# An NNMF convolution and three layers on one core: another order of VectorE's work in the factor loop, and other orders and banks in the layers' last 11 steps

### What is the reference?

```python
def body(i, h):                                   # 25 times
    recon = conv_transpose2d(h, w, padding, groups)
    ratio = x / (recon + EPS)
    h = h * conv2d(ratio, w, padding, groups)
    h = h / (h.sum(axis=1, keepdims=True) + EPS)  # sum over the channels
    return h
...
x = x + nnmf_conv2d(relu(x_norm), w_nnmf)
xl = xl + (gelu(layernorm(xl) @ w1 + b1) @ w2 + b2)
t = t + attention(layernorm(t))                   # linear: no softmax
t = t + ffn(layernorm(t))                         # products in fp8, sums rounded to fp16
```

### What does the change do?

In the factor loop VectorE's step did the first half's product of image s-1 (L670) and then the norm of image s-2 (L675, L678, L682); now the norm stands first. In the layers the steps 40 to 50 get a loop of their own on TensorE, VectorE and ScalarE, with the same stages in other orders; there APPLY writes bank 0 and RESTORE bank 1, where before both wrote OUT's bank 6. Steps 0 to 39 keep their order; the stages became functions.

```diff
             if st.again(0) is not None:
                 inverse_times_x(st, 0)
                 inverse_times_x(st, 1)
-            if (task := st.task(LAG_CONV)) is not None:
-                n, _, q = task
-                dve.wait_ge(S["update_ready"], 2 * q + 1)
-                dve.tensor_tensor(half(h[0:CORE, n], 0), bank_half(UPDATE, 0), half(h[0:CORE, n], 0), ALU.mult)\
-                    .then_inc(S["first_u_ready"], 1)
             if (task := st.task(LAG_SUM)) is not None:
                 ...
                 dve.tensor_tensor(h[0:CORE, n], over_groups(sums), h[0:CORE, n], ALU.mult).then_inc(S["h_ready"], 1)
+            if (task := st.task(LAG_CONV)) is not None:
+                n, _, q = task
+                dve.wait_ge(S["update_ready"], 2 * q + 1)
+                dve.tensor_tensor(half(h[0:CORE, n], 0), bank_half(UPDATE, 0), half(h[0:CORE, n], 0), ALU.mult)\
+                    .then_inc(S["first_u_ready"], 1)
...
+TAIL = ALL_CHUNKS + A_VK + 1
...
+        APPLY_BANKS, RESTORE_BANKS = (OUT_BANK, 0), (OUT_BANK, 1)
+        def apply_rows(c):
+            return psum[0:FULL, APPLY_BANKS[c + B_APPLY >= TAIL], 0:CHUNK]
+        def restored_rows(c):
+            return psum[0:WIDE, RESTORE_BANKS[c + B_RESTORE >= TAIL], 0:CHUNK]
...
 # ScalarE
-                    for step in range(STEPS):
+                    for step in range(TAIL):
+                        round_out(step)
...
+                        f_std(step)
+                        round_hidden(step)
+                        f_square(step)
...
+                    for step in range(TAIL, STEPS):
+                        f_std(step)
+                        f_square(step)
+                        round_hidden(step)
+                        round_out(step)
...
 # TensorE (steps below TAIL: f_variance, f_out, ..., apply, f_hidden, ..., restore, ...)
-                            take(OUT_BANK, S["attn_added"], c + 1)
+                        take(APPLY_BANKS[step >= TAIL], S["attn_added"], c + 1)
...
-                            take(OUT_BANK, S["f_added"], c + 1)
+                        take(RESTORE_BANKS[step >= TAIL], S["f_added"], c + 1)
...
+                    for step in range(TAIL, STEPS):
+                        f_variance(step)
+                        apply(step)
+                        f_hidden(step)
+                        f_out(step)
+                        restore(step)
...
 # VectorE (steps below TAIL: ..., f_bias, attention_added, feed_forward_added, feed_forward_norm, ..., relu, ...)
+                    for step in range(TAIL, STEPS):
+                        attention_added(step)
+                        feed_forward_norm(step)
+                        relu(step)
+                        f_bias(step)
+                        feed_forward_added(step)
```

More of the change, by code:

```diff
@@ L991, in std, with round_out, f_std, round_hidden @@
                     act.activation(std0_sq[:, n, b], std0[:, n, b], ACT.Square).then_inc(LN[n]["std0_sq"], 1)
+                def round_out(step):
+                    if (task := chunk(step, B_OUT)) is not None:
+                        c, b = task, task % 2
+                        act.wait_ge(S["f_out"], c + 1)
+                        act.activation(o16[:, b], psum[0:WIDE, OUT_BANK, 0:CHUNK], ACT.Copy).then_inc(S["f_o16"], 1)
+                def f_std(step):
+                    if (task := chunk(step, B_VAR)) is not None:
+                        std(FFN, task)
+                def round_hidden(step):
+                    if (task := chunk(step, B_HIDDEN)) is not None:
+                        c, b = task, task % 2
+                        act.wait_ge(S["f_hidden"], c + 1)
+                        act.activation(y16[:, b], psum[0:2 * TILE, H_BANK:H_BANK + TILES, 0:CHUNK], ACT.Copy)\
+                            .then_inc(S["f_y16"], 1)
+                def f_square(step):
+                    if (task := chunk(step, B_APPLY)) is not None:
+                        squared(FFN, task, attn_at, S["attn_added"])
                 def steps():
                     log_exp_tables = False
-                    for step in range(STEPS):
[L996 to L1000, removed]
+                    for step in range(TAIL):
+                        round_out(step)
                         stds = any(chunk(step, stage) is not None for stage in (B_VAR, A_VAR, A_VAR2))
@@ L1058, in _ @@
                 pe.wait_ge(centring_ready, 3)
-                def steps():
[L1061 to L1077, removed]
+                reader = {}
@@ new lines, in take, with var @@
+                def take(bank, done, count):
+                    if bank in reader:
+                        pe.wait_ge(*reader[bank])
+                    reader[bank] = (done, count)
+                def var(n, task):
+                    c, b = task, task % 2
+                    pe.wait_ge(LN[n]["square"], c + 1)
+                    take(VAR_BANK + n, LN[n]["newton"], c + 1)
+                    pe.matmul(psum[0:WIDE, VAR_BANK + n, 0:CHUNK], pair_ones[:], square[:, n, b], start=True, stop=True)\
+                        .then_inc(LN[n]["var"], 1)
@@ new lines, in f_variance, with f_out @@
+                def f_variance(step):
+                    if (task := chunk(step, B_VAR)) is not None:
+                        var(FFN, task)
+                def f_out(step):
+                    if (task := chunk(step, B_OUT)) is not None:
+                        c, b = task, task % 2
+                        pe.wait_ge(prepared, PREPARED)
+                        pe.wait_ge(S["f_act"], c + 1)
+                        take(OUT_BANK, S["f_o16"], c + 1)
+                        for m in range(TILES):
+                            last = pe.matmul(psum[0:WIDE, OUT_BANK, 0:CHUNK], f2[:, m, :], act8[:, b, m],
+                                             start=(m == 0), stop=(m == TILES - 1))
+                        last.then_inc(S["f_out"], 1)
@@ new lines, in apply @@
+                def apply(step):
+                    if (task := chunk(step, B_APPLY)) is not None:
+                        c, b = task, task % 2
+                        pair = c // CHUNKS
+                        if c % CHUNKS == 0:
+                            pe.wait_ge(S["mix_copied"], 2 * pair + 2)
+                        take(APPLY_BANKS[step >= TAIL], S["attn_added"], c + 1)
+                        pe.matmul(apply_rows(c), mix[:, pair % 2], normed[:, c % RING], start=True, stop=True)\
+                            .then_inc(S["applied"], 1)
@@ new lines, in f_hidden @@
+                def f_hidden(step):
+                    if (task := chunk(step, B_HIDDEN)) is not None:
+                        c, b = task, task % 2
+                        pe.wait_ge(prepared, PREPARED)
+                        pe.wait_ge(LN[FFN]["normed"], c + 1)
+                        for m in range(TILES):
+                            take(H_BANK + m, S["f_y16"], c + 1)
+                        for m in range(TILES):
+                            last = pe.matmul(psum[0:2 * TILE, H_BANK + m, 0:CHUNK], f1[:, m, :], quant[:, b],
+                                             start=True, stop=True)
+                        last.then_inc(S["f_hidden"], 1)
@@ L1078, in steps, with restore @@
+                def restore(step):
+                    if (task := chunk(step, B_RESTORE)) is not None:
+                        c, b = task, task % 2
+                        take(RESTORE_BANKS[step >= TAIL], S["f_added"], c + 1)
+                        pe.matmul(restored_rows(c), restoring[:], attn_at(c), start=True, stop=True)\
+                            .then_inc(S["restored"], 1)
+                def steps():
+                    for step in range(TAIL):
                         if step == A_HIDDEN:
@@ L1095, in steps @@
                             pe.matmul(psum[0:WIDE, VK_BANK, KW], vk[:], w_ff[:], start=True, stop=True).then_inc(S["kw"], 1)
[L1096 to L1101, removed]
-                            take(OUT_BANK, S["attn_added"], c + 1)
[L1103 to L1115, removed]
+                        apply(step)
+                        f_hidden(step)
                         if (task := chunk(step, A_VAR2)) is not None:
                             var(ATTN, task)
-                        if (task := chunk(step, B_RESTORE)) is not None:
-                            c, b = task, task % 2
-                            take(OUT_BANK, S["f_added"], c + 1)
-                            pe.matmul(psum[0:WIDE, OUT_BANK, 0:CHUNK], restoring[:], attn_at(c), start=True, stop=True)\
-                                .then_inc(S["restored"], 1)
+                        restore(step)
                         if (task := chunk(step, A_CENTRE)) is not None:
@@ L1258, in _, with f_bias, attention_added @@
                 centring_matrix()
+                def f_bias(step):
+                    if (task := chunk(step, B_OUT)) is not None:
+                        c, b = task, task % 2
+                        dve.wait_ge(S["f_o16"], c + 1)
```

(52 more changed lines are left out.)

### Where does the old version spend its time?

The page is one execution under the profiler, slowest core; times in us unless marked ns, Lnnn a source line. Parts: engine busy times, 40 slices in busy tenths (PEclk is TensorE's granted clock), DMA queues, the critical chain, the costliest instruction groups (busy, mean ns, idle before and its releaser), DMA issues. The chain is left out here.

```text
span 3408.2 us, 48382 instructions
## 1 busy us (share of the span) xinstructions
PE 3223.5 (95%) x16286; PEld 2607.2 (76%) x16286; DVE 2768.5 (81%) x3432; ACT 2178.6 (64%) x3018; POOL 1779.2 (52%) x1194
## 2 busy tenths in 40 slices
PE   6899999999999999999999999999999996898876
PEld 3688888888888888888888888888888885455542
DVE  4788888888888888888888888888888886557764
ACT  4556666666666666666666666666666663788863
POOL 4555555555555555555555555555555554343320
PEclk9999999999999999999999999999999998899996
DMA  5111111111111111111111111111111113211000
GB/s 121 15 19 19 20 18 18 18 18 18 19 18 20 18 18 18 18 19 19 19 19 18 18 18 18 19 19 19 19 18 18 18 30 71 38 29 36 15 15 22
DMA packets 99122, 80.80 MB, mean 24 GB/s; under 512 B 43702, under 2 KB 98302, under 8 KB 99070
## 3 DMA queue, kind: packets, MB, share of 16 engines
q1 hardware_dynamic: 90814, 79.77, 14.9%
q10 hardware_dynamic: 8256, 0.38, 0.2%
HBM read 19.85 MB, written 14.49 MB: 10 GB/s over the span
## 5 line engine op out<-in xcount | busy, mean ns | idle before, releaser
L312 POOL TENSOR_TENSOR ratio_lo<-ratio,ratio_hi 120x784 fp32r<-120x784 f32 x400 | 688.8, 1743 | 696.0 <-ACT ratio_hi L505 696.0
L327 POOL TENSOR_TENSOR h_lo<-h,h_hi 120x784 fp32r<-120x784 f32 x384 | 660.0, 1738 | 493.5 <-ACT h_hi L546 493.5
L108 PE MATMUL banks<-ratio_hi,taps_hi 120*96 120x392 f32 x2400 | 835.8, 348 | 21.4 <-issue 9.9
L108 PE MATMUL banks<-h_hi,taps_hi 120*96 120x392 f32 x2316 | 816.2, 352 | 18.1 <-DVE h L682 3.8
L108 PE MATMUL banks<-ratio_lo,taps_hi 120*96 120x392 f32 x2400 | 833.1, 347 | 0.0
L108 PE MATMUL banks<-ratio_hi,taps_lo 120*96 120x392 f32 x2400 | 831.5, 346 | 0.0
L108 PE MATMUL banks<-h_lo,taps_hi 120*96 120x392 f32 x2316 | 800.7, 346 | 0.0
L108 PE MATMUL banks<-h_hi,taps_lo 120*96 120x392 f32 x2316 | 797.3, 344 | 0.0
L505 ACT ACTIVATE ratio_hi<-ratio 120x784 fp32r<-120x784 f32 x400 | 322.0, 852 | 712.4 <-DMA ratio<-ratio 708.3
L591 DVE SCALAR_TENSOR_TENSOR banks<-banks,rinv 96x784 f32<-96x784 f32 x384 | 375.8, 979 | 242.8 <-ACT rinv L486 242.8
L108 PEld LDWEIGHTS banks<-h_hi,taps_hi 120*96 120x96 f32 x2316 | 372.6, 161 | 134.1 <-DVE h L682 86.8
(11 more groups left out here) (186 smaller groups left out, 3748.6 us busy)
## 6 DMA issues: line engine op xcount, KB each, us to landing
ratio<-ratio SPq DMA_DIRECT2D x400, 63.0 KB
h<-h SPq DMA_DIRECT2D x384, 63.0 KB
xn<-x_scratch SPq DMA_DIRECT2D x32, 147.0 KB
h_scratch<-h SPq DMA_DIRECT2D x64, 73.5 KB
h_in<-h_scratch SPq DMA_DIRECT2D x16, 294.0 KB, 6.1
out<-result SPq DMA_DIRECT2D x16, 294.0 KB, 3.9
x_in<-in_x SPq DMA_DIRECT2D x16, 168.0 KB, 5.1
x_scratch<-in_x SPq DMA_DIRECT2D x8, 294.0 KB, 6.4
```

The source lines that it names most:

```text
L108: last = pe.matmul(out, T[taps][:, kind, t, :], v[:, g * BLOCKS:(g + 1) * BLOCKS, at:at + SIDE], start=(n == 0), stop=(n == 3 * TAPS - 1))
L312: pool.tensor_tensor(inner_half(ratio_lo, k), rows_of(half(ratio[:, n % 2], k)), inner_half(ratio_hi, k).bitcast(F32), ALU.subtract).then_ ...
L327: pool.tensor_tensor(inner_half(h_lo, k), rows_of(half(h[:, n], k)), inner_half(h_hi, k).bitcast(F32), ALU.subtract).then_inc(S["h_lo_read ...
```

### How long did it take before?

| what | value |
|---|---|
| time, median of 3 runs | 3409.57 us (3407.51 to 3411.37) |
| the profiled execution, its own time | 3409.92 us |
| its span in the trace | 3408.2 us |
| TensorE matmul busy | 3223.5 us, 95% |
| VectorE busy | 2768.5 us, 81% |
| ScalarE busy | 2178.6 us, 64% |
| GpSimd busy | 1779.2 us, 52% |
| granted TensorE clock, mean | 0.976 |

### What was predicted before the run?

The prediction took TensorE to bound the factor loop, waiting for VectorE's norm product, and to stop for readers of a shared bank in the layers' last steps. Loop 63 us plus layers 29 us made 92 us: 3317 us, range 3298 to 3342.

### Did it help?

Change in run time: -2.8%.

The changed kernel took 3315.32 us (median of 4 runs, 3309.75 to 3318.37) against 3410.47 us for the kernel before, a ratio of 0.9716 (95% interval 0.9704 to 0.9728): 95 us less, where 3317 us were forecast. The profiled execution took 3316.03 us, with a span of 3314.3 us and a mean granted clock of 0.982.

The account below looks back on a forecast made before the run.

Parts of the forecast that it names:

- The size of a loop wait, 0.33 us times 191, or 63 us: Factor loop: TensorE's weight loads wait for VectorE's norm product 191 times, about 0.33 us lost each, about 63 us.
- That the norm would end before TensorE asks: Factor loop: without line 670 ahead, the norm starts some 0.8 us earlier and line 682 ends near 1506.85.
- I expect the whole loss back: Factor loop: moving line 670 behind the norm chain recovers all 191 waits of 0.33 us, about 63 us.
- the forecast's own way to slower: Factor loop: VectorE idles for the sum's later inverse, stretching 191 steps by 0.3 us, about 3438 us; slower had chance 0.04.
- The layers' step of 6.3 us, 29 us in all: Layers' last 11 steps: a step falls from 9.2 to about 6.3 us; eight full steps 23 us, draining ones 6.
- the 6 us for the draining steps: Layers' last 11 steps: gain claimed for the draining steps, beside 23 us for the eight full ones.
- 10 us more: Layers' last steps: extra gain should the clock rise to 2.4 GHz, with ScalarE and VectorE bounding the step.
- Its 5 us: Layers' last steps: step time near 5 us, bound by ScalarE and VectorE, should the clock rise to 2.4 GHz.
- nothing within a step holds TensorE up: Layers' last 11 steps: own banks and new order end TensorE's stops for readers, so a step takes its busy time.

### Why was the prediction right in sum, and where two of its steps missed?

The forecast was 3317 us, the kernel took 3315.3. The main cause of the outcome is the one named: in the factor loop VectorE did another product, the first half's, of 0.96 us, ahead of the chain that multiplies h by its norm. So the norm ended 0.20 us after TensorE was due at the bank that it is read from (1507.63 against 1507.43 us in the step read), and TensorE stopped 191 times, about 0.33 us lost each; with the norm ahead of the first half's product those waits vanish. With the loop's order alone changed the kernel took 3350.7 us, 60 us less than the 3411 us of before. The second part is the layers' last 11 steps, with another order on three engines and banks of their own for two matmul groups: with their change alone the kernel took 3371.4 us, 40 us less.

- **The size of a loop wait, 0.33 us times 191, or 63 us: right.** Between the first and the last reconstructed ratio the loop is 64.3 us shorter, a step 13.56 us instead of 13.89, and TensorE shows no gap in 600 us.
- **That the norm would end before TensorE asks: right.** The forecast put its end 3.0 us after that of VectorE's last product for the ratio (line 599); it came 3.02 us after it and 0.57 us before the matmul that needs the bank.
- **"I expect the whole loss back": right for the steady loop, but this step failed in the opening.** It took the steady step for all steps. In the loop's opening there is no reconstruction, so VectorE is idle while it waits for the sum's inverse, up to 5.3 us in a step, and used to do the first half's product in that wait. Now the product comes behind the norm. From the third norm to the sixth nothing hides it: 42.1 us in the changed kernel, 37.8 us in the kernel before and 37.8 us in the changed kernel with the old order put back in the opening alone. That is 4.3 us of the 7.1 us that the opening grew by in the two traces; 0.8 us of it fall in a step with the same granted clock in both orders, the rest in two steps whose clock is lower too. The other 2.8 us lie ahead of the third norm, where both orders take the same time (51.4 us) and the kernel before ran at a higher granted clock (1.00 and 0.91 against 0.84 and 0.83 in the first two stretches). This is the forecast's own way to slower, a VectorE that stands idle for the inverse with the product behind it; it is real, but only in the opening, and none of these waits shows in the steady loop. With the old order in the opening alone the kernel took 3309.1 us, 6 us less than the change; the intervals of these times overlap, so the finding rests on the traces.
- **The layers' step of 6.3 us, 29 us in all: the term was mis-sized.** A step takes 5.0 us on average, and the part brought 37 us in the trace and 40 alone. The forecast called 6.3 us TensorE's busy time at the low clock; the three steps that it read, 19.6 us busy at a granted clock of 0.57, make 6.5 us each, and no row stood behind the 6 us for the draining steps. The larger miss is the clock: with the stops gone the granted clock in these steps rose from 0.57 to 0.82, and the same matmul pair (APPLY, the attention's mix) takes 0.82 us instead of 1.65 in four of eight steps. The forecast had this case ("10 us more") beside its sum, and not in it. Its 5 us came true, but not by busy time alone, as it put it: VectorE's 12.1 and ScalarE's 11.1 us in three steps make 4.0 and 3.7 us a step, and in the kernel after TensorE is 84% and VectorE 81% busy there, so that no one engine fills the step. That activity takes TensorE from a low to a full rate is what the Trainium skill says in "TensorE: Matmul & The Clock Gate", section "What's actually happening". The trace agrees with two rates, 1.65 and 0.82 us for one matmul pair, and with the direction.
- **That with own banks and the new order "nothing within a step holds TensorE up": nearly.** The forecast gave no share to either. With only the shared bank put back the kernel took 3325.7 us, 10 us more than the change; with only the orders put back 3339.9 us, 25 us more; with both put back 3350.7 us, 35 us more. The orders are worth about twice the banks, and the two add up. Some stops are left: in these eight steps the matmul pair RESTORE, behind the output, still waits 3.1 us in all for the sum of the step before.

The two misses, 4 to 7 us lost in the opening and 8 to 11 more won in the layers, cancelled for the most part. That was luck: the sum was closer than its terms.

### What carries over to other kernels?

When two operations of one engine are swapped, look for the steps in which the engine waits for the input of the one that moves ahead: there the other one was free, and now it is not, unless another wait follows that takes it in. A wait that a trace counts 191 times can be priced from one step and multiplied, but the steps without it, at the ends of a pipeline, need a look of their own. And where TensorE stops at the low clock, a change that closes its gaps can be worth more than the gaps: here 2.6 us of a step were idle, and the step fell by 4.2 us. Size the step at both clock levels, and see which engine is the limit at the higher one.

### What did the runs show of the hardware that was not expected?

In every other of the layers' last steps, four times in all, a small VectorE operation, 392 elements of 16 bits in SBUF, takes 1.12 us instead of 0.32. Both kinds, with GpSimd's product beside them, in the kernel after (start, us, row, idle before):

```profile
3273.09 0.32 DVE L1315 TENSOR_SCALAR r<-o,cols 112x392 f16<-112x392 f16 x1
...
3273.39 1.01 POOL L953 TENSOR_TENSOR scaled<-t_attn,std 112x392 f32<-112x392 f32 x1 [4.83 <-ACT std L998]
...
3277.81 1.01 POOL L953 TENSOR_TENSOR scaled<-t_attn,std 112x392 f32<-112x392 f32 x1 [3.41 <-ACT std L998]
3277.82 1.12 DVE L1315 TENSOR_SCALAR r<-o,cols 112x392 f16<-112x392 f16 x1
...
3279.03 0.57 DVE L1334 TENSOR_TENSOR result<-banks,r 112x392 f32<-112x392 f32 x1
3279.65 0.91 PE L1147 MATMUL banks<-t_attn,restoring 114*112 114x392 f32 x2 [0.97 <-DVE result L1334]
```

Where it starts 0.01 us behind GpSimd's product it ends 0.12 us behind it; where it starts ahead, it takes 0.32 us. The Trainium skill, "SBUF — State Buffer", section "SBUF: two separate sides", says that VectorE in its two-port modes and GpSimd take a shared pair of ports in turns, each for a whole instruction. The rows fit that, and in the same step TensorE waits 0.97 us for the sum behind it. In the kernel before, the operation ran some 1.2 us ahead of GpSimd's in the last steps and took 0.32 us all 32 times. The steps alternate with it: those from APPLY to APPLY that hold the slow operation take 6.1 us, those between them 4.1 to 4.2. What it costs the kernel was not tried.

The opening does not take the same time twice, even in one order. From the first sum to the first reconstructed ratio the four runs with the new order took 102.8, 102.9, 103.9 and, at a granted clock of 0.91 between 96 and 192 us where the other three had 0.84 to 0.86, 99.4 us; the three with the old order took 95.7, 96.8 and 98.6 us, at 0.93, 0.91 and 0.89. The difference by order lies between the third norm and the sixth: 42.1 us in three of the runs with the new order and 37.8 us in two with the old. The other two ran the first of these steps at a granted clock of 0.90 (new order) and 0.89 (old order) instead of 1.00 and took 43.9 and 40.1 us. So the order costs about 4 us; the rest goes with the clock ahead of the third norm.
